# Expert layer's head: layer-norm statistics in pairs of groups ahead of the low parts, and four buffers of scaled rows

## The diff under test

The statistics tiles get room for all eight groups. The statistics are taken in five parts: group 0, group 1, then groups 2 and 3, 4 and 5, 6 and 7 together; statistics and aggregation of a part are one step on VectorE and one chain on GpSimd. VectorE's order becomes: parts 0, 1 and 2, low part 0, part 3 (groups 4, 5), low parts 1 and 2, part 4 (groups 6, 7), low parts 3 to 7. The scaled rows get two more buffers, which lie in `h32`, the tile that the first shared group's Gelu output fills later; ScalarE waits for the stores from these and for the last turn before that output.

```diff
         xn = [area(b, 0, GT, D) for b in early_bufs[0:2]]
+        xn += [h32[:, KH // 2 * n:KH // 2 * (n + 1), :].rearrange("p c (t d) -> p (c t) d", d=D) for n in range(2)]
+        XN = len(xn)
...
-        stats = sb("stats", [P, 2, GT, 6])
-        mean_var = sb("mean_var", [P, 2, GT, 2])
-        var_eps = sb("var_eps", [P, 2, GT])
-        rstd, shift = sb("rstd", [P, 2, GT]), sb("shift", [P, 2, GT])
+        stats = sb("stats", [P, G, GT, 6])
+        mean_var = sb("mean_var", [P, G, GT, 2])
+        var_eps = sb("var_eps", [P, G, GT])
+        rstd, shift = sb("rstd", [P, G, GT]), sb("shift", [P, G, GT])
+
+        PARTS = [slice(0, 1), slice(1, 2)] + [slice(g, g + 2) for g in range(2, G, 2)]
+        part_of = [n for n, part in enumerate(PARTS) for g in range(part.start, part.stop)]
...
-            def rsqrt(g):
-                p = g % 2
-                if g > 1:
-                    pool.wait_ge(xn_done, g - 1)
-                wait_apart(pool, k, agg_done, g + 1)
...
+            for n, part in enumerate(PARTS):
+                wait_apart(pool, k, agg_done, n + 1)
+                pool.tensor_scalar(var_eps[:, part, :], mean_var[:, part, :, 1], EPS, None, ALU.add).then_inc(eps_done, 1)
+                pool.tensor_scalar(shift[:, part, :], mean_var[:, part, :, 0], -1.0, None, ALU.mult).then_inc(eps_done, 1)
+                pool.wait_ge(eps_done, 2 * n + 1)
+                half = k.neg_half[:, 0:GT].unsqueeze(1).to_broadcast([P, part.stop - part.start, GT])
+                pool.tensor_tensor(rstd[:, part, :], var_eps[:, part, :], half, ALU.pow).then_inc(rstd_done, 1)
+                pool.wait_ge(eps_done, 2 * n + 2)
+                pool.wait_ge(rstd_done, n + 1)
+                pool.tensor_tensor(shift[:, part, :], shift[:, part, :], rstd[:, part, :], ALU.mult).then_inc(shift_done, 1)
...
-                sp.dma_start(xn_groups[g], xn[g % 2][:, :, :]).then_inc(kept[g % 2], 16)
+                sp.dma_start(xn_groups[g], xn[g % XN][:, :, :]).then_inc(kept[g % XN], 16)
...
-                p = g % 2
-                if g > 1:
-                    act.wait_ge(x_turned, g - 1)
-                    act.wait_ge(kept[p], 16 * (g // 2))
-                act.wait_ge(shift_done, g + 1)
+                if g >= XN:
+                    act.wait_ge(x_turned, g - XN + 1)
+                    act.wait_ge(kept[g % XN], 16 * (g // XN))
+                act.wait_ge(shift_done, part_of[g] + 1)
...
+            for n in range(2, XN):
+                act.wait_ge(kept[n], 16 * (G // XN))
+            act.wait_ge(x_turned, G)
             hidden(shared_bias, 0, 0, False)
...
+            def statistics(n):
+                for g in range(PARTS[n].start, PARTS[n].stop):
+                    if k.ffns == 1 and g % 2 == 0:
+                        dve.wait_ge(k.x_in[g // 2], 16)
+                    for t in range(GT):
+                        last = dve.bn_stats(stats[:, g, t, :], k.x[:, GT * g + t, :])
                 last.then_inc(stats_done, 1)
-
-            def aggregate(g):
-                if g > 1:
-                    dve.wait_ge(shift_done, g - 1)
-                wait_apart(dve, k, stats_done, g + 1)
-                for t in range(GT):
-                    last = dve.bn_aggr(mean_var[:, g % 2, t, :], stats[:, g % 2, t, :])
+                wait_apart(dve, k, stats_done, n + 1)
+                for g in range(PARTS[n].start, PARTS[n].stop):
+                    for t in range(GT):
+                        last = dve.bn_aggr(mean_var[:, g, t, :], stats[:, g, t, :])
                 last.then_inc(agg_done, 1)
...
-            for g in range(G):
-                if k.ffns == 1 and g % 2 == 0:
-                    dve.wait_ge(k.x_in[g // 2], 16)
-                statistics(g)
-                aggregate(g)
-                if g > 1:
-                    x_low(g - 2)
-            x_low(G - 2)
-            x_low(G - 1)
+            statistics(0)
+            statistics(1)
+            statistics(2)
+            x_low(0)
+            statistics(3)
+            x_low(1)
+            x_low(2)
+            statistics(4)
+            for g in range(3, G):
+                x_low(g)
```

More of the change, by code:

```diff
@@ L380, in ffn @@
         xn_done, x_turned, slots_parted, shift_done = sem("xn_done"), sem("x_turned"), sem("slots_parted"), sem("shift_done")
-        kept = [sem("kept0"), sem("kept1")]
+        kept = [sem(f"kept{n}") for n in range(XN)]
         chunk_named, chunk_found, tokens_ready = sem("chunk_named"), sem("chunk_found"), sem("tokens_ready")
@@ L393, in _ @@
         def _(pool):
-            def rsqrt(g):
-                p = g % 2
-                if g > 1:
-                    pool.wait_ge(xn_done, g - 1)
-                wait_apart(pool, k, agg_done, g + 1)
[L399 to L405, removed]
-            for g in range(G):
-                rsqrt(g)
+            for n, part in enumerate(PARTS):
[8 more added lines that the diff above has]
+                pool.tensor_tensor(shift[:, part, :], shift[:, part, :], rstd[:, part, :], ALU.mult).then_inc(shift_done, 1)
             w.w1_low(pool, 0)
@@ L429, in _ @@
             pool.wait_ge(tokens_ready, 1)
-            for p in range(2):
-                wait_apart(pool, k, kept[p], 16 * (G // 2))
+            for n in range(XN):
+                wait_apart(pool, k, kept[n], 16 * (G // XN))
             for n in range(CYCLE + 1):
@@ L495, in scale @@
             def scale(g):
-                p = g % 2
-                if g > 1:
-                    act.wait_ge(x_turned, g - 1)
-                    act.wait_ge(kept[p], 16 * (g // 2))
-                act.wait_ge(shift_done, g + 1)
+                if g >= XN:
+                    act.wait_ge(x_turned, g - XN + 1)
+                    act.wait_ge(kept[g % XN], 16 * (g // XN))
+                act.wait_ge(shift_done, part_of[g] + 1)
                 for t in range(GT):
-                    last = act.activation(xn[p][:, t, :], k.x[:, GT * g + t, :], ACT.Identity, scale=rstd[:, p, t:t + 1],
-                                          bias=shift[:, p, t:t + 1])
+                    last = act.activation(xn[g % XN][:, t, :], k.x[:, GT * g + t, :], ACT.Identity, scale=rstd[:, g, t:t + 1],
+                                          bias=shift[:, g, t:t + 1])
                 last.then_inc(xn_done, 1)
@@ L594, in _ @@
         def _(dve):
-            def statistics(g):
-                for t in range(GT):
-                    last = dve.bn_stats(stats[:, g % 2, t, :], k.x[:, GT * g + t, :])
-                last.then_inc(stats_done, 1)
-            def aggregate(g):
-                if g > 1:
-                    dve.wait_ge(shift_done, g - 1)
-                wait_apart(dve, k, stats_done, g + 1)
-                for t in range(GT):
-                    last = dve.bn_aggr(mean_var[:, g % 2, t, :], stats[:, g % 2, t, :])
+            def statistics(n):
[4 more added lines that the diff above has]
+                        last = dve.bn_stats(stats[:, g, t, :], k.x[:, GT * g + t, :])
+                last.then_inc(stats_done, 1)
+                wait_apart(dve, k, stats_done, n + 1)
+                for g in range(PARTS[n].start, PARTS[n].stop):
+                    for t in range(GT):
+                        last = dve.bn_aggr(mean_var[:, g, t, :], stats[:, g, t, :])
                 last.then_inc(agg_done, 1)
@@ L865, in turn_x @@
                     for t in range(GT):
-                        last = pe.transpose(turn_bufs(g)[:, kd, t * P:(t + 1) * P], xn[g % 2][:, t, kd * P:(kd + 1) * P], k.ident[:, :])
+                        last = pe.transpose(turn_bufs(g)[:, kd, t * P:(t + 1) * P], xn[g % XN][:, t, kd * P:(kd + 1) * P], k.ident[:, :])
                 last.then_inc(x_turned, 1)
```

## What the kernel has to compute

```python
def _layernorm(x, axis=-1, eps=1e-05):
    m = jnp.mean(x, axis=axis, keepdims=True)
    v = jnp.var(x, axis=axis, keepdims=True)
    return (x - m) / jnp.sqrt(v + eps)

def _L0_ffn_ref(hidden, ...):              # D=256, H=512, E=8, TOP_K=2
    flat = hidden.reshape(T, d)
    router_probs = jax.nn.softmax(flat @ router_w + router_b, axis=-1)
    topk_probs, topk_idx = jax.lax.top_k(router_probs, TOP_K)
    weights = jnp.zeros_like(router_probs).at[jnp.arange(T)[:, None], topk_idx].add(topk_probs)
    shared_out = _gelu(flat @ sw1 + sb1) @ sw2 + sb2
    h1 = _gelu(jnp.einsum('td,edh->teh', flat, rw1) + rb1[None])
    expert_out = jnp.einsum('teh,ehd->ted', h1, rw2) + rb2[None]
    return shared_out + jnp.einsum('ted,te->td', expert_out, weights)

x = x + 0.5 * _L0_ffn_ref(_layernorm(x), ...)
x = x + _L0_attn_ref(_layernorm(x), ...)
x = x + 0.5 * _L0_ffn_ref(_layernorm(x), ...)
```

## Where the time went without the edit

| what | value |
|---|---|
| median of 3 runs | 1263.23 us (1258.51 to 1265.16) |
| the profiled execution's own time | 1259.0 us |
| span of its profile | 1257.3 us |
| mean granted TensorE clock | 0.962 of full |
| PE busy | 1103.7 us, 88% |
| DVE (VectorE) busy | 871.9 us, 69% |
| ACT (ScalarE) busy | 692.3 us, 55% |
| POOL (GpSimd) busy | 461.9 us, 37% |
| aggregation of one group's statistics on VectorE | 0.38 us |
| second head, ScalarE idle before the scale of the last group | 1.39 us, for GpSimd's shift |

### Profiler output for the unedited kernel

One profiled execution on the slowest core, in us unless ns is written; L12 is line 12 of the kernel. 1 busy time (PEld: TensorE's weight loads), 2 busy tenths in 40 slices (PEclk: granted clock), 3 DMA queues, 4 the chain that ended last, 5 costly groups with the idle time before them and its releaser, 6 DMA issues. The chain is left out here.

```text
span 1257.3 us, 22023 instructions
## 1 busy us (share of the span) xinstructions
PE 1103.7 (88%) x7179; PEld 981.3 (78%) x7179; DVE 871.9 (69%) x1771; ACT 692.3 (55%) x1164; POOL 461.9 (37%) x496
## 2 busy tenths in 40 slices
PE   3799789999999599999999999846998999999991
PEld 2579689999998578878878888735887899999881
DVE  4697456666667487987987976756973666666658
ACT  3634366666666255555555556455444666666640
POOL 3301446777764311111111110132023677767530
PEclk9899899999999799999999999979998999999996
DMA  7200465666663201001001000031014566666639
GB/s 239 68 1 17 130 214 185 196 196 196 195 183 101 76 34 34 35 0 33 33 0 33 0 2 1 1 118 51 1 47 122 176 197 196 196 196 197 173 118 337
DMA packets 89738, 136.02 MB, mean 108 GB/s; under 512 B 9125, under 2 KB 58185, under 8 KB 89673
## 3 DMA queue, kind: packets, MB, share of 16 engines
q1 hardware_dynamic: 74080, 94.13, 23.7%
q0 software_dynamic: 14976, 40.91, 10.5%
q10 hardware_dynamic: 616, 0.16, 0.1%
HBM read 102.14 MB, written 33.03 MB: 108 GB/s over the span
## 5 line engine op out<-in xcount | busy, mean ns | idle before, releaser
L909 PE MATMUL ffn_out_ps<-ffn_w_hi,ffn_h_hi 128*128 128x256 f32 x880 | 255.9, 291 | 14.4 <-DVE x L637 10.4
L909 PE MATMUL ffn_out_ps<-ffn_w_lo,ffn_h_hi 128*128 128x256 f32 x880 | 251.6, 286 | 0.0
L909 PE MATMUL ffn_out_ps<-ffn_w_hi,ffn_h_lo 128*128 128x256 f32 x880 | 251.4, 286 | 0.0
L417 POOL DMA_INDIRECT ffn_rows_in<-xn_rows,slot_tokens x156 | 178.3, 1143 | 197.4 <-issue 109.9
L425 POOL DMA_INDIRECT slot_y<-ffn_rows_out,slot_outs x156 | 173.4, 1112 | 156.1 <-DVE ffn_rows_out L648 118.1
L534 ACT ACTIVATE ffn_h_hi<-ffn_h 128x512 fp32r<-128x512 f32 (+1 forms) x248 | 138.2, 585 | 115.0 <-PE ffn_out_ps L909 114.8
L615 DVE TENSOR_TENSOR ffn_h_lo<-ffn_h,ffn_h_hi 128x512 fp32r<-128x512 f32 (+1 forms) x248 | 147.1, 627 | 77.3 <-ACT ffn_h_hi L534 77.1
L909 PEld LDWEIGHTS ffn_out_ps<-ffn_w_hi,ffn_h_hi 128*128 128x128 f32 x880 | 171.3, 195 | 17.4 <-issue 9.7
L909 PEld LDWEIGHTS ffn_out_ps<-ffn_w_lo,ffn_h_hi 128*128 128x128 f32 x880 | 171.5, 195 | 0.4
L909 PEld LDWEIGHTS ffn_out_ps<-ffn_w_hi,ffn_h_lo 128*128 128x128 f32 x880 | 171.3, 195 | 0.0
L525 ACT ACTIVATE ffn_h<-ffn_hid_ps,job_b 128x512 f32<-128x512 f32 (+1 forms) x184 | 111.8, 621 | 87.8 <-PE ffn_hid_ps L896 82.1
(11 more groups left out here) (310 smaller groups left out, 2535.8 us busy)
## 6 DMA issues: line engine op xcount, KB each, us to landing
ffn_w_in<-in_rw SPq DMA_DIRECT2D x92, 512.0 KB, 3.8
xn_rows<-ffn_early SPq DMA_DIRECT2D x16, 512.0 KB, 3.0
attn_expert_out<-slot_y SPq DMA_DIRECT2D x8, 1024.0 KB, 5.6
combine_got<-slot_y SPq DMA_DIRECT2D x8, 1024.0 KB, 12.2
ffn_b_in<-in_rb SPq DMA_DIRECT2D x46, 128.0 KB, 4.2
x<-in_x SPq DMA_DIRECT2D x4, 1024.0 KB, 7.2
ffn_w_in<-in_sw SPq DMA_DIRECT2D x8, 512.0 KB, 4.0
out_x<-x SPq DMA_DIRECT2D x8, 512.0 KB, 8.0
```

What stands on the lines that cost most here:

```text
L417: pool.indirect_dma_start(rows_in[j.at][:, t, :], None, dram["xn_rows"], bass.IndirectOffsetOnAxis(ap=k.slot_tokens[:, j.cols + t:j.cols + ...
L909: last = pe.matmul(out_ps[:, t // 2, (t % 2) * D:(t % 2 + 1) * D], h[:, c, t * P:(t + 1) * P], w2[:, c, :], start=(c == 0 and n == 0 and t ...
```

## A guess before measuring

ScalarE was taken to pace both heads; the earlier last copies shift everything behind: 1263.2 - 5.4 - 4.5 = 1253.3 us. It predicted 1253.5 us, 8 in 10 between 1248 and 1260 us.

## On the chip

The kernel now needs 0.96% less time.

| | before | after |
|---|---|---|
| median | 1260.87 us (4 runs, 1257.33 to 1265.16) | 1250.29 us (4 runs, 1245.71 to 1251.46) |
| ratio | | 0.9904, 95% interval 0.9878 to 0.9930 |
| span of the profiled execution | 1257.3 us | 1244.0 us |
| mean granted TensorE clock of it | 0.962 | 0.967 |
| VectorE, ScalarE, GpSimd busy | 871.9, 692.3, 461.9 us | 871.3, 691.8, 456.2 us |

The kernel became 0.96% faster by the ratio (the two medians alone differ by 10.6 us, 0.84%, well inside the ratio's interval). The work of VectorE and ScalarE is the same; GpSimd has 5.7 us less, since it runs five chains a head instead of eight. What went is waiting in the two heads. The median of before carries one more run here than in the table ahead of the prediction (1263.23 us then); the ratio uses this one.

A forecast was written before the change was run, and what follows sets the result against it.

The forecast's parts named there:

- a ring: In both heads, a group's statistics sit behind the low part of two groups earlier, which itself waits for ScalarE.
- ScalarE paces the head: In both heads ScalarE scales a group (2.07 us) and copies the turned group before it (1.00 us), some 3 us a group.
- every second scale waits: On ScalarE, waits for store or shift: 8.4 us in the first head, 6.5 us in the second.
- The two terms of the sum: The last copies come some 5.4 us earlier in the first head and 4.5 us earlier in the second.
- GpSimd's power on eight numbers a partition: In a pair's chain on GpSimd, perhaps 1.9 us for eight numbers against 1.03 us for four.
- Everything behind the head shifts whole: Logits, routing on VectorE and the TensorE-bound jobs start from the last copies and move by the full 5.4 and 4.5 us.
- a denser head costs clock later: After the heads TensorE is granted less clock; time stays or rises to about 1266 us; slower had chance 0.04.
- What pairing does: In both heads, groups 4 and 5, and 6 and 7, share one statistics step, so only one scale of each pair waits.
- the waits that stay: Scales of groups 2, 4 and 6 still wait: about 3 us in the first head, about 2 in the second.

## Looking back

### Why the prediction was right

**Main cause, shown.** The time fell by 0.96% (interval 0.70% to 1.22%, that is 8.8 to 15.4 us of 1260.87) because VectorE takes statistics further ahead of the low parts, which opens a ring between VectorE, GpSimd and ScalarE in both heads. With this order and only two buffers of scaled rows the kernel took 1252.1 us, 0.9928 of the time before, and the heads were 7.5 us shorter. With the four buffers and the old order it took 1259.9 us, 0.9991 of the time before, and the heads were 2.4 us shorter. With both the heads are 10.8 us shorter.

A head is measured here from the start of its first statistics to the start of its last low part. Times are us, one profile each, two for the change:

| kernel | first head | between the heads | second head | behind it | heads, saved | ratio |
|---|---|---|---|---|---|---|
| before | 37.58 | 775.55 | 36.60 | 396.91 | | 1 |
| four buffers, old order | 35.43 | 778.46 | 36.34 | 396.55 | 2.4 | 0.9991 |
| new order in pairs, two buffers | 34.83 | 775.92 | 31.89 | 396.25 | 7.5 | 0.9928 |
| the change | 31.87 | 775.15 | 31.52 | 394.70 | 10.8 | 0.9904 |
| the change again | 31.88 | 777.58 | 31.52 | 396.13 | 10.8 | 0.9899 |
| new order, single groups, four buffers | 29.46 | 775.89 | 28.91 | 397.58 | 15.8 | 0.9877 |

The saved times in the heads are in the order of the ratios: 15.8 us against 1.23% of 1260.3 (15.5 us), 7.5 against 9.1, 2.4 against 1.1, 10.8 against 12.1 and 12.7. Each agrees with its ratio within the interval.

**ScalarE paces the head and every second scale waits in a ring: right, with one link misread.** The forecast was that of 8.4 us of such waits in the first head about 3 stay and of 6.5 in the second about 2. 2.68 and 2.37 us stayed. It said that a group's statistics sit behind the low part of two groups earlier; in the trace of before it is three. These rows of VectorE and GpSimd show it for group 3 in the first head and group 5 in the second (start us, us, what, [idle before <-releaser]):

```profile
19.95 1.22 DVE L610 TENSOR_TENSOR ffn_xT_lo<-ffn_turn_ps,ffn_xT_hi 128x1024 fp32r<-128x1024 f32 x1 [3.75 <-ACT ffn_xT_hi L509]
21.09 1.39 DVE L597 BATCH_NORM_STATS2 ffn_stats<-x 128x6 f32<-128x256 f32 x4
...
841.60 1.22 DVE L610 TENSOR_TENSOR ffn_xT_lo<-ffn_turn_ps,ffn_xT_hi 128x1024 fp32r<-128x1024 f32 x1 [2.35 <-ACT ffn_xT_hi L509]
842.74 1.40 DVE L597 BATCH_NORM_STATS2 ffn_stats<-x 128x6 f32<-128x256 f32 x4
...
846.78 0.20 POOL L405 TENSOR_TENSOR ffn_shift<-ffn_shift,ffn_rstd 128x4 f32<-128x4 f32 x1
```

The low part of group 2 (841.60) waits for ScalarE's high part, the statistics of group 5 (842.74) come behind it, their shift is done at 846.98 us, and ScalarE's scale of group 5 starts at 847.10 after 2.66 us of waiting. The wait is reported at ScalarE though it begins where VectorE stands still for an earlier high part: in the first head VectorE sat 3.75 us idle ahead of its first low part (19.95) and took the statistics of group 3 only behind it. The new order takes groups 2 and 3 ahead of every low part, 4 and 5 behind that of group 0, and 6 and 7 behind that of group 2. The Trainium skill, page "Perfetto Trace Analysis", section "Per-engine timelines", states that the execution queues of ScalarE, VectorE and GpSimd are strict FIFO; the trace agrees, the statistics of group 3 standing through those 3.75 us behind a low part that still waited.

**The two terms of the sum: close, the second partly by luck.** 5.4 and 4.5 us were forecast, 5.71 and 5.08 measured, both repeated within 0.01 us in a second profile. In the first head the waits account for it: 0.3 us less stayed than forecast. GpSimd's power on eight numbers a partition, which stands ahead of each of them, was estimated at 1.9 us and took 1.67. In the second head 0.4 us more of the waits stayed than forecast, so they give only 4.10 us. The other 1.0 us lies in short gaps that the forecast left out; the largest is 0.53 us before ScalarE's last high part, spent before the change on a wait for TensorE and absent after it. The total of 1253.3 us starts from a median of 1263.2; more runs of the kernel before put that at 1260.3 to 1260.9, which is most of the 3 us between forecast and measurement.

**Everything behind the head shifts whole: right within some 3 us of scatter.** Between the heads the six profiles took 775.2 to 778.5 us and behind the second head 394.7 to 397.6. The two profiles of the changed kernel differ by 2.4 and 1.4 us there, about as much as they differ from the kernel before (by 0.40 and 2.03 us, and by 2.21 and 0.78). So the 2.2 us saved behind the second head in the first profile belong mostly to that execution. In the stretch that begins 13.4 us behind the start of the last low part the granted clock was 0.83 before, 1.00 in the one profile of the change and 0.83 in the other (0.83 is a mixture of the two levels, 2.4 and 1.2 GHz). That a denser head costs clock later, which was named as the way to a slower kernel, did not show: the kernel with the shortest heads has the longest stretch behind them, 397.58 us, but by only 0.7 us more than before, less than the change's own profiles differ.

**What pairing does: wrong.** The forecast put the opening of the ring down to a shared statistics step for two groups, "so only one scale of each pair can wait". With the same order on VectorE but each group aggregated and shifted by itself the kernel took 1245.9 us, 0.9877 of the time before, and the scales of groups 2 to 6 in the second head followed one another with no wait. What opens the ring is where the statistics stand in VectorE's order; joining two groups only delays the first one's shift, by the second's 1.3 us of statistics, a longer aggregation (0.64 or 0.81 us for 0.38) and a longer power (1.67 for 1.04). It cost 2.4 and 2.6 us of the heads. The forecast counted this cost as the waits that stay, and didn't see that it could be had without.

### What to carry to other kernels

Where engines pass small results in a circle and one of them serves two roles in order, first move the early role ahead in that engine's order; more buffers help only the wait that a buffer's holder ends, here one store of 3.2 us at the start (2.4 us of the heads with the old order, 3.3 us with the new one). Running ahead and working in batches are separate choices: a batch delays its first member by the whole batch, so hand over each member by itself unless the fixed cost saved lies on the path. A gain in a stage that everything else starts from can be read by the distance between two marks in it; these distances repeated to 0.01 us where the stretches outside them differed by 2.4 and 1.4 us and whole executions of the changed kernel spread over some 10 us.

### What the runs showed of the hardware

GpSimd's power (the instruction that makes the reciprocal deviation) took 1.04 us on 128x4 and 1.67 us on 128x8 elements: by these two, 0.16 us for each element of a partition on top of 0.41 us. Its additions and multiplications took 0.20 to 0.26 us at either width. In the trace of before, the first store of scaled rows in the first head, issued at 16.9 us, landed 6.2 us later, against a median of 3.0 us for the 16 stores of both heads. Two weight loads issued before it landed at 20.3 and 21.7 us, and the DMA engines moved 353 to 371 GB/s from 16 to 22 us. In both kernels with two buffers this was the only time that a store held ScalarE (3.2 and 3.6 us).
